# Local transformer layers: eight PSUM banks as one pool, and a new order of each engine's work in a tile slot

## The edit

The PSUM banks become one pool of eight, and tables say which bank each product of an even and of an odd slot uses; the scores of even and odd slots have different banks. TensorE gets one order for even and one for odd slots. The second feed-forward product with its residual, and the variance, move from the odd slot to the next even one, and the first feed-forward product is spread over two slots. VectorE adds the rotated halves at the start of the next slot, directly before the multiplication by the norms; the second cosine product stands before the maximum and subtraction of the scores. The blocks of the softmax are transposed one slot earlier, and in odd slots GpSimd normalises before its swap.

Cut to its core; not shown are the same renamings of banks elsewhere, the queue's program, which follows the blocks, and the two functions `gated` and `normalised`, which hold what stood in the slot before.

```diff
-        ring = [ctx.enter_context(nc.psum_tensor(f"d_ring{k}", [P, 512], F32)) for k in range(3)]
-        sp = ctx.enter_context(nc.psum_tensor("d_sp", [P, 2, 8, 2 * WIN], F32))
-        op = ctx.enter_context(nc.psum_tensor("d_op", [P, 8, P], F32))
-        ff = ctx.enter_context(nc.psum_tensor("d_ff", [P, 2, FB], F32))
-
-        def ff_bank(c):
-            return (op[:, 0:4, :].rearrange("p c t -> p (c t)"), op[:, 4:8, :].rearrange("p c t -> p (c t)"), ff[:].rearrange("p a t -> p (a t)"))[c]
+
+        pair = [ctx.enter_context(nc.psum_tensor(f"d_pair{k}", [P, 2, 512], F32)) for k in range(4)]
+
+        def bank(b):
+            return pair[b // 2][:, b % 2, :]
+
+        QK_AT = ((2, 0, 3, 6), (6, 4, 5, 1))
+        TURN_AT = ((7, 0, 5, 4), (7, 6, 5, 7))
+        V_AT = ((2, 0), (1, 4))
+        SP = [pair[k][:].rearrange("p o (j c) -> p o j c", c=2 * WIN) for k in (2, 1)]
+        op = pair[3][:].rearrange("p a (c t) -> p (a c) t", t=P)
+        W1_AT = (0, 2, 3)
+        WO_AT, C_AT, VAR_AT, BC_AT, W2_AT = 4, 0, 4, 1, 1
...
-            for n in range(TILES, TILES + 6):
+            for n in range(TILES, TILES + 7):
...
                     def values(c):
-                        eng.wait_ge(t_evac, 4 * (n - 1) + 2 * (c + 1))
-                        eng.matmul(ring[2 - c][:, :], xin[1 - p][:, :], wqkv[:, bass.ds(par_v, 1), (4 + c) * 512:(5 + c) * 512].rearrange("p l n -> p (l n)"),
+                        eng.matmul(bank(V_AT[u][c]), xin[1 - p][:, :], wqkv[:, bass.ds(par_v, 1), (4 + c) * 512:(5 + c) * 512].rearrange("p l n -> p (l n)"),
                                    start=True, stop=True).then_inc(v_ready, 1)
...
                         eng.wait_ge(t_evac, 4 * n)
                         if f:
-                            eng.wait_ge(sub_ready, n - 1)
                             eng.wait_ge(kcarry, n - 1)
+                        sp = SP[u]
...
+                    def widened(c, lo, w):
+                        for part, at in ((1, 0), (0, FB)):
+                            mm = eng.matmul(bank(W1_AT[c])[0:w, at:at + FB], w1[:, part * FF + lo:part * FF + lo + w], xn[:, :],
+                                            start=True, stop=True, skip_group_check=True)
+                        mm.then_inc(w1_ready, 1)
+
+                    def even_slot():
+                        near, far = live(6), live(8)
+                        if f:
+                            eng.wait_ge(sub_ready, n - 1)
+                        if near:
+                            eng.wait_ge(csq_ready, k - 2)
+                            eng.wait_ge(cx_ready, k - 2)
+                        if a:
+                            eng.wait_ge(xin_ready, n + 1)
+                            qk(0)
+                            qk(1)
+                            qk(2)
+                        if live(4):
+                            eng.wait_ge(ot_ready, n - 3)
+                        if a:
+                            qk(3)
+                        if f:
+                            eng.wait_ge(v_evac, 2 * (n - 1))
+                        if near:
+                            for t in range(2):
+                                mm = eng.matmul(bank(VAR_AT)[:, t:t + 1], cx_sq[:, t * P:(t + 1) * P], mean_col[:, :], start=True, stop=True, skip_group_check=True)
+                            mm.then_inc(var_done, 1)
+                        if far:
+                            eng.wait_ge(w2_in, (layer(n - 8) + 1) * 32)
+                            eng.wait_ge(hid_ready, 3 * (k - 3))
+                            for at, (c, lo, w) in enumerate(FFO):
+                                mm = eng.matmul(bank(W2_AT)[:, 0:FB], w2[0:w, c, :], hid[0:w, c, :], start=(at == 0), stop=(at == 2))
+                            mm.then_inc(w2_ready, 1)
+                        if s:
+                            eng.wait_ge(rope_ready, n)
+                            turn(0)
+                            raw_read(0)
+                            values(0)
+                            raw_read(1)
+                            turn(1)
+                            if f:
+                                eng.wait_ge(t_evac, 4 * (n - 2) + 3)
+                            turn(2)
+                        if near:
+                            if far:
+                                eng.wait_ge(x2_ready, k - 3)
+                            eng.wait_ge(diag_ready, k - 2)
+                            eng.matmul(bank(BC_AT)[:, 0:FB], ones[:, :], rstd_diag[:].rearrange("p u t -> p (u t)"), start=True, stop=True).then_inc(bc_ready, 1)
+                            eng.wait_ge(ve_ready, k - 2)
+                        if s:
+                            turn(3)
+                            turn_read(1)
+                            values(1)
+                            scores()
+                        if g:
+                            raw_read(3)
+                            attended()
+                        if near:
+                            eng.wait_ge(w1_in, (layer(n - 6) + 1) * 16)
+                            eng.wait_ge(xn_ready, k - 2)
+                            raw_read(2)
+                            widened(*FFO[0])
+
+                    def odd_slot():
+                        late, mid = live(7), live(5)
+                        if a:
+                            eng.wait_ge(xin_ready, n + 1)
+                            if live(4):
+                                eng.wait_ge(ot_ready, n - 3)
+                            qk(0)
+                        if f:
+                            eng.wait_ge(v_evac, 2 * (n - 1))
+                        if late:
+                            widened(*FFO[1])
+                        if f:
+                            eng.wait_ge(sub_ready, n - 1)
+                        if a:
+                            qk(1)
+                        if late:
+                            widened(*FFO[2])
+                        if a:
+                            qk(2)
+                            qk(3)
+                        if s:
+                            if live(4):
+                                eng.wait_ge(ot_ready, n - 3)
+                            eng.wait_ge(rope_ready, n)
+                            turn(0)
+                            raw_read(0)
+                            turn(1)
+                        if mid:
+                            eng.wait_ge(wo_in, (layer(n - 5) + 1) * 16)
+                            eng.wait_ge(ot_ready, n - 3)
+                            raw_read(1)
+                            for c in range(8):
+                                mm = eng.matmul(bank(WO_AT)[:, 0:FB], wo[:, c, :], ot[:, c, :, :].rearrange("p u t -> p (u t)"),
+                                                start=(c == 0), stop=(c == 7))
+                            mm.then_inc(wo_ready, 1)
+                        if s:
+                            raw_read(2)
+                            turn(2)
+                            turn_read(0)
+                            turn(3)
+                            raw_read(3)
+                            values(0)
+                        if mid:
+                            if late:
+                                eng.wait_ge(hid_ready, 3 * (k - 3) + 2)
+                            eng.wait_ge(x1_ready, k - 1)
+                            eng.matmul(bank(C_AT)[:, 0:FB], center[:, :], x1s[:, bass.ds(eng.snap(column(n - 5)), FB)], start=True, stop=True).then_inc(c_ready, 1)
+                        if late:
+                            eng.wait_ge(hid_ready, 3 * (k - 2))
+                        if s:
+                            scores()
+                            if not mid:
+                                raw_read(1)
+                            values(1)
+                        if g:
+                            attended()
+
...
                     def blocks():
-                        eng.wait_ge(pn_ready, n - 2)
-                        if live(4):
-                            eng.wait_ge(band_ready, 128 * (n - 3))
-                        eng.transpose(own_t[:], probs[1 - p][:, :, WIN:2 * WIN])
-                        eng.transpose(prev_t[:], probs[1 - p][:, :, 0:WIN])
+
+                        eng.wait_ge(pn_ready, n - 1)
+                        if g:
+                            eng.wait_ge(band_ready, 128 * (n - 2))
+                        eng.transpose(own_t[:], probs[p][:, :, WIN:2 * WIN])
+                        eng.transpose(prev_t[:], probs[p][:, :, 0:WIN])
                         eng.drain().then_inc(blocks_ready, 1)
...
                     def rotated():
-                        eng.wait_ge(cos_done, n + 1)
-                        eng.wait_ge(swap_ready, n + 1)
-                        flat = qk_part[p][:].rearrange("p a h d -> p (a h d)")
+
+                        eng.wait_ge(cos_done, n)
+                        eng.wait_ge(swap_ready, n)
+                        flat = qk_part[1 - p][:].rearrange("p a h d -> p (a h d)")
```

(134 more changed lines are left out.)

71 lines of the change are left out of this document (19 added, 52 removed).

## The computation

```python
def attn_layer(x, Wqkv, qs, ksc, Wo):
    ...
    q = l2norm(q) * qs
    k = l2norm(k) * ksc
    ...
    q = q * cos * scale + rotate_half(q) * sin * scale
    inv = 1.0 / scale
    k = k * cos * inv + rotate_half(k) * sin * inv
    out = local_attention(q, k, v)
    out = out.transpose(0, 2, 1, 3).reshape(b, n, INNER)
    return out @ Wo

def ffn_layer(x, g, bln, W1, b1, W2, b2):
    mu = x.mean(-1, keepdims=True)
    var = ((x - mu) ** 2).mean(-1, keepdims=True)
    xn = (x - mu) / jnp.sqrt(var + 1e-05) * g + bln
    hg = xn @ W1 + b1
    a, gate = jnp.split(hg, 2, -1)
    return a * jax.nn.gelu(gate, approximate=False) @ W2 + b2
```

## Baseline

| what | us |
|---|---|
| median of 3 runs | 7357.33 |
| lowest and highest | 7355.12, 7366.33 |
| the profiled execution, its own time | 7357.27 |
| the profiled execution, its span | 7355.0 |

### Profiler output for the unedited kernel

How to read it: one execution, slowest core, us unless ns; L and a number is a source line. 1 busy time by engine, 2 the same in 40 slices (tenths; PEclk the granted TensorE clock), 3 DMA queues, 4 the chain that set the end, 5 groups by cost and what they waited for, 6 DMA issues and landing times. The chain is left out here.

```text
span 7355.0 us, 148821 instructions
## 1 busy us (share of the span) xinstructions
PE 5433.0 (74%) x55030; PEld 3293.8 (45%) x55030; DVE 4220.0 (57%) x5698; ACT 2963.7 (40%) x4797; POOL 2646.5 (36%) x1392
## 2 busy tenths in 40 slices
PE   4727775295867859488888888888888888888885
PEld 3524443021222212255555555555555555555554
DVE  4352113241423233678777777777777777777775
ACT  0002222032222313355555555555555555555552
POOL 0000000000000000566556665665566666666662
PEclk8758888597887969799999999999999999999997
DMA  0000000301000010111111111111111111111111
GB/s 17 0 7 26 26 26 19 50 1 26 1 17 9 0 26 0 60 33 30 31 50 29 32 29 50 29 32 29 49 29 32 29 50 32 29 30 36 30 31 40
DMA packets 153434, 202.65 MB, mean 28 GB/s; under 512 B 40904, under 2 KB 79698, under 8 KB 151614
## 3 DMA queue, kind: packets, MB, share of 16 engines
q1 hardware_dynamic: 153312, 201.04, 12.0%
HBM read 63.67 MB, written 11.53 MB: 10 GB/s over the span
## 5 line engine op out<-in xcount | busy, mean ns | idle before, releaser
L1594 POOL TENSOR_TENSOR d_qk_swap<-d_qk_raw,d_rot 128x512 f32<-128x512 f32 x768 | 971.7, 1293 | 987.8 <-ACT d_qk_raw L1317 987.8
L1601 POOL TENSOR_TENSOR d_rnorm<-d_sq_clip,neg_half 128x32 f32<-128x32 f32 x192 | 1048.6, 5461 | 414.2 <-DVE d_sq_clip L1474 414.0
L99 POOL TENSOR_TENSOR ln_post_rstd<-ln_post_var,neg_half 128x8 f32<-128x8 f32 x16 | 26.9, 1683 | 2920.6 <-DVE ln_post_var L80 2920.6
L1154 PE MATMUL d_ring<-d_wqkv,d_xin 128*128 (+1 forms) x1536 | 795.9, 647 | 144.4 <-ACT d_qk_raw L1317 64.6
L866 DVE TENSOR_REDUCE c_mx<-c_ps 128x1 f32<-128x512 f32 (+3 forms) x768 | 417.1, 556 | 774.4 <-PE c_ps L737 770.6
L834 ACT ACTIVATE c_pt<-c_ps 128x512 f32<-128x512 f32 (+1 forms) x640 | 354.5, 555 | 1122.3 <-PE c_ps L752 1120.3
L1169 PE MATMUL d_ring<-ident,d_qk_part 128*128 128x128 f32 x3072 | 451.1, 288 | 278.8 <-ACT d_qk_raw L1317 168.8
L766 PE MATMUL c_ps<-c_pt,c_vg 128*32 128x512 f32 (+3 forms) x1536 | 632.2, 509 | 4.7 <-DVE c_ots L871 4.7
L1470 DVE TENSOR_REDUCE d_sq_sum<-d_qk_sq 128x32 f32<-128x2048 f32 x192 | 438.7, 2285 | 224.9 <-ACT d_qk_sq L1324 222.0
L1169 PEld LDWEIGHTS d_ring<-ident,d_qk_part 128*128 128x128 f32 x3072 | 349.1, 144 | 463.6 <-ACT d_qk_raw L1317 224.8
L1154 PEld LDWEIGHTS d_ring<-d_wqkv,d_xin 128*128 128x128 f32 x1536 | 293.4, 205 | 519.7 <-issue 407.4
(11 more groups left out here) (256 smaller groups left out, 9534.3 us busy)
## 6 DMA issues: line engine op xcount, KB each, us to landing
d_band<-d_own_t SPq DMA_DIRECT2D x768, 64.0 KB, 2.0
d_band<-d_prev_t SPq DMA_DIRECT2D x576, 64.0 KB, 2.0
d_v_prev<-d_v SPq DMA_DIRECT2D x191, 128.0 KB, 2.3
b_w<-in_L_ffn_w SPq DMA_DIRECT2D x64, 256.0 KB, 3.3
d_band_prev<-d_prev_t SPq DMA_DIRECT2D x192, 64.0 KB, 2.0
d_wqkv<-in_L_ffn_Wqkv SPq DMA_DIRECT2D x6, 1536.0 KB, 9.3
c_kp<-c_k_scratch SPq DMA_DIRECT2D x30, 256.0 KB
c_qp<-c_q_scratch SPq DMA_DIRECT2D x24, 256.0 KB
```

The lines of the kernel that those rows point to most:

```text
L1154: eng.matmul(ring[c % 3][:, :], xin[p][:, :], wqkv[:, bass.ds(par, 1), c * 512:(c + 1) * 512].rearrange("p l n -> p (l n)"), start=True, s ...
L1594: mm = eng.tensor_tensor(qk_swap[:, which, :, out:out + hd], qk_raw[:, which, :, src:src + hd], rot[:, bass.ds(par, 1), which, 1, bass.ds( ...
L1601: eng.tensor_tensor(rnorm[:, :], sq_clip[:, :], neg_half[:, 0:2 * HEADS], ALU.pow).then_inc(rn_ready, 1)
```

## Forecast, written ahead of the run

The prediction took each 43.6 us pair as a ring of waits between engines, ended by VectorE and TensorE waiting on each other in the odd slot. Net 3.5 us a pair: 7357 - 333 + 5 = 7029 us, 8 in 10 within 6880 to 7220.

## Measured

Faster: a run takes 6.6% less time than it did.

The changed kernel takes 6869.5 us (median of 4 runs, 6864.1 to 6883.0) where the kernel before takes 7356.2 us. The ratio is 0.934, with a 95% interval from 0.932 to 0.936: 487 us less. The forecast was 7030 us with a range from 6880 us, so the side was right and the size too small; the median lies 10 us under the range.

What follows compares the result with a forecast made beforehand.

Steps and rivals of the forecast that it cites:

- VectorE's waits for the squares and for the gates: VectorE waiting for ScalarE in the local layers: 23.8 + 18.5 us in 460 us, 4.0 us a pair, forecast to stay.
- the waits before the second residual and the variance: VectorE's waits on TensorE in the odd slot: 34.8 + 12.0 us in 460 us, 4.4 us a pair, forecast as gained.
- New waits: About 1 us a pair set against the gain, the addition standing directly before the multiplication that the transposes wait for.
- The way to slower: 2.29 us addition behind the subtraction, exposed before transposes in both slots, GpSimd's swap waiting too: about 7470 us; slower 0.13.

## Review

### Why the prediction was wrong in size

**Main cause.** The gain of 487 us comes for the most part from two things together: the move of the second feed-forward product and of the variance to the even slot, and the new order of VectorE and GpSimd as a whole. With both, but with the old banks and TensorE's order otherwise old, the kernel took 7006.3 us: 350 us of the 487 us. Neither does it without the other. The move alone took 7250.9 us, 105 us of gain; the changed kernel with only the product and its residual put back into the odd slot, everything else new, took 7334.5 us, 22 us of gain. The other 137 us (7006.3 to 6869.5 us) go with the pool of banks and the TensorE order that it allows: VectorE's idle time before the first residual falls from 253 to 83 us between the two.

**The step that failed.** The forecast left VectorE's waits for the squares and for the gates, 4.0 us a pair or 380 us, as they were, because ScalarE's order does not change. ScalarE's order did not, but VectorE's did, and so did the time at which it asks. These two waits fell from 225 + 156 us over the local layers to 11 + 21 us, 349 us that the forecast had not counted. The banks have no part in that: with the whole order and the old banks the two waits are 10 and 20 us. The squares are the order's doing: VectorE now has the addition, a cosine and a residual to do before it asks for them, and with the product and the variance moved alone, without that order, they still cost 253 us. The wait for the gates is the move's doing: it was down to 26 us with the move alone.

**The term that was over-sized.** The forecast took 4.4 us a pair, 418 us, for the waits before the second residual and the variance. They fell from 302 + 118 us to 16 + 80 us, 324 us. And this gain is not that of the move by itself: moved alone in the kernel before, it brought 105 us (7250.9 us), because the wait for the product came back as one of 417 us for the variance.

**New waits.** About 1 us a pair was put against the gain, 95 us, with the addition before the transposes as its reason. The blocks and the first residual wait 48 + 15 us before and 79 + 83 us after, 99 us more: the size was right by luck, since the waits are in other places than the one named. Besides, VectorE is 76 us longer at work (4220 to 4296 us), which the forecast did not have. In all -349 - 324 + 99 + 76 = -498 us, against 487 us measured; the rest of VectorE's idle time changed by small amounts both ways. That the time came out only 10 us below the forecast's range is luck in part: the 94 us counted too much for two waits made up for some of the 349 us not counted for the other two.

**The way to slower.** It was that the addition, moved behind the subtraction, would be exposed before the transposes. Part of it is there: TensorE's transposes wait for the multiplication, mostly in odd slots, 207 us over the local layers of the changed kernel, 2.08 us in one of them:

```profile
5300.02 1.06 PE L1165 MATMUL d_pair<-ident,d_qk_part 128*128 128x128 f32 x8 [2.08 <-DVE d_qk_part L1547]
```

But the same addition fills the time in which TensorE does the first products. Put back to the end of the slot in the changed kernel, it cost 444 us (7313.3 us); with TensorE kept busy by idle products in that wait the same kernel took 7059.6 us, so about 254 us of the 444 us went with a fall of TensorE's clock.

**What stays open.** How much of the 137 us is the banks and how much TensorE's order was not separated, nor what GpSimd's earlier normalising is worth by itself, and the pool of banks was not tried without the new order of VectorE. Part of the 137 us may be the clock: with as many instructions TensorE is 118 us less busy in the changed kernel (5297 against 5415 us), and from 3300 to 6600 us its granted clock is 0.97 against 0.94.

### What to carry to other kernels

When engines wait for each other in a ring, price every wait of the critical engine, also those for an engine whose program does not change: what that engine is given to do before it asks may end them. Moving one wait away usually uncovers the next one (here 105 us of an expected 418 us), so a part that is worth little alone can still be needed by the whole: undoing either of two single parts cost 444 or 465 us of the 487 us here. Look also at how long TensorE stands still at each such point: here a wait that grew from 1.8 to 4.2 us made the products behind it take 6.63 in place of 3.69 us.

### What the runs showed of the hardware

TensorE's granted clock. The changed kernel with the addition put back to the end of the slot took 7313.3 us, and the same with idle products that keep TensorE busy 7059.6 us. The stretch from 5000 to 5400 us of the two reads (window, length, busy us of PE, PEld, DVE, ACT and POOL, then granted clock as a share of full speed, DMA share, GB/s):

```profile
5000.00:5400.00 400.00, 339.65 (x4388) 225.42 (x4384) 306.51 (x307) 223.63 (x351) 238.26 (x127) 0.89 0.16 39
```

```profile
5000.00:5400.00 400.00, 365.81 (x4752) 239.94 (x4747) 334.86 (x334) 239.15 (x381) 256.20 (x133) 1.00 0.17 43
```

In the first TensorE stood 4.16 us before the four first products of an even slot, and these took 6.63 us at a granted clock of 0.55, most of the time at the lower of its two levels, 1.2 GHz (0.50):

```profile
5138.98:5145.61 6.63, 6.63 (x11) 2.87 (x11) 1.60 (x1) 3.34 (x5) 0.00 (x0) 0.55 0.17 40
```

In the second it hardly stood there and the granted clock was 1.00, its upper level of 2.4 GHz. The Trainium skill, "TensorE: Matmul & The Clock Gate", Part 1, states that the clock has these two levels and falls to the lower after idling; the traces agree. In the changed kernel itself the pause is mostly 1.2 or 1.7 to 1.8 us, and behind pauses of 1.7 to 1.8 us the same products took 3.69 us in some pairs and 5.39 us in others; what decides between them was not found.

VectorE and GpSimd. Two of VectorE's instructions have become longer on the same shapes in the changed kernel. The normalisation of 128 x 256 takes 1099 ns in the mean where it took 413 ns, and the clip of 128 x 32 takes 346 ns where it took 189 ns; 96 and 192 of them make 66 + 30 us. The timeline of the changed kernel from 5281 to 5291 us:

```profile
5283.09 4.96 POOL L1694 TENSOR_TENSOR d_qk_swap<-d_qk_raw,d_rot 128x512 f32<-128x512 f32 x4
...
5287.58 0.50 DVE L1536 TENSOR_SCALAR d_sq_clip<-d_sq_sum 128x32 f32<-128x32 f32 x1
5288.01 1.90 POOL L1681 TENSOR_TENSOR d_probs<-d_probs,d_prec 128x1024 f32<-128x1024 f32 x1
...
5288.94 1.12 DVE L1599 TENSOR_SCALAR d_xn<-d_xn,d_ln_gb 128x256 f32<-128x256 f32 x1 [0.40 <-issue]
```

Each begins while a GpSimd instruction runs and ends 0.03 and 0.15 us after it has ended (5288.08 after 5288.05, 5290.06 after 5289.91). The Trainium skill, "SBUF — State Buffer", section "Who interferes with whom", states that VectorE and GpSimd share a pair of ports as an exclusive lock, and that a tensor_scalar in a two-port mode that comes second is held until the other instruction ends. The trace agrees in the times, 1.12 us in place of 0.41 us; the mode itself it does not show.
